# Edges taken as 400 rows of 125 and selected per target tile by one-hot matmuls, with marks whose compared index is innermost and ranks made in the loop

**Profiler page.** How to read it: one execution, slowest core, us unless ns; L and a number is a source line. 1 busy time by engine, 2 the same in 40 slices (tenths; PEclk the granted TensorE clock), 3 DMA queues, 4 the chain that set the end, 5 groups by cost and what they waited for, 6 DMA issues and landing times. The chain is left out here.

```text
span 2274.3 us, 31238 instructions
## 1 busy us (share of the span) xinstructions
PE 1810.5 (80%) x10515; PEld 1309.6 (58%) x10515; DVE 923.4 (41%) x1945; ACT 483.7 (21%) x1111; POOL 358.2 (16%) x430
## 2 busy tenths in 40 slices
PE   1598999986898565099991999999999925599991
PEld 1498999985898455066660444555544415366660
DVE  5755899985764153024436000001000046433334
ACT  1201888881110111011111100000000011122220
POOL 2100333320000001301111000000000000255550
PEclk9755999996999775599995999999999965799996
DMA  3100444440021600533316654344565325022226
GB/s 72 57 1 10 130 139 139 139 134 18 1 75 58 124 1 13 125 101 106 105 28 155 172 144 117 107 112 109 157 161 154 88 62 165 24 57 58 59 54 169
DMA packets 128140, 210.24 MB, mean 92 GB/s; under 512 B 36001, under 2 KB 104806, under 8 KB 127577
## 3 DMA queue, kind: packets, MB, share of 16 engines
q1 hardware_dynamic: 95442, 176.59, 28.9%
q0 software_dynamic: 27376, 26.54, 4.2%
q10 hardware_dynamic: 5212, 5.67, 0.9%
HBM read 140.97 MB, written 70.75 MB: 93 GB/s over the span
## 5 line engine op out<-in xcount | busy, mean ns | idle before, releaser
L1922 PE MATMUL bank_w<-strips_w,room_w 125*128 125x500 f32 (+1 forms) x700 | 269.2, 546 | 22.1 <-DVE room_w L1976 20.1
L1922 PE MATMUL bank_w<-strips_w,later_w 125*128 125x500 f32 (+1 forms) x700 | 264.1, 538 | 3.2 <-DVE aggT_w L1983 1.6
L1922 PEld LDWEIGHTS bank_w<-strips_w,room_w 125*128 125x128 f32 x700 | 128.4, 193 | 165.1 <-issue 144.5
L1922 PEld LDWEIGHTS bank_w<-strips_w,later_w 125*128 125x128 f32 x700 | 126.0, 190 | 141.7 <-issue 139.7
L708 DVE TENSOR_TENSOR hot_b<-hot_b,marks 125x1512 bf16<-125x1512 bf16 (+1 forms) x175 | 150.9, 863 | 23.1 <-DVE hot_b L701 0.5
L801 PE MATMUL p_cw<-hot_b 125*125 125x252 bf16 x625 | 152.6, 279 | 7.7 <-ACT h L756 3.5
L804 PE MATMUL p_cw<-hot_b 125*125 125x126 bf16 x1250 | 151.7, 221 | 0.0
L804 PEld LDWEIGHTS p_cw<-hot_b 125*125 125x125 bf16 x1250 | 146.5, 139 | 0.0
L737 POOL COPY degs_now<-marks 125x16 bf16 (+3 forms) x175 | 93.0, 532 | 333.2 <-PE p_cw L804 192.4
L1005 PE MATMUL p_agg<-xparts,counts 125*125 125x192 bf16 x1250 | 111.1, 251 | 14.4 <-PEq L63 14.4
L1005 PEld LDWEIGHTS p_agg<-xparts,counts 125*125 125x125 bf16 x1250 | 109.5, 141 | 14.7 <-issue 14.7
(11 more groups left out here) (402 smaller groups left out, 2730.7 us busy)
## 6 DMA issues: line engine op xcount, KB each, us to landing
strips_w<-weights_dram SPq DMA_DIRECT2D x50, 875.0 KB
strips_w<-weights_dram SPq DMA_DIRECT2D x50, 492.2 KB
weights_dram<-h SPq DMA_DIRECT2D x100, 218.8 KB
w_f<-in_L_ffn_w_dram SPq DMA_DIRECT2D x16, 1024.0 KB
weights_dram<-h SPq DMA_DIRECT2D x75, 164.1 KB
w_all<-in_L_ffn_W_dram SPq DMA_DIRECT2D x16, 512.0 KB
y_u<-results_dram SPq DMA_DIRECT2D x10, 560.0 KB
strips_w<-weights_dram SPq DMA_DIRECT2D x50, 101.6 KB
```

Source lines behind the costliest of these rows:

```text
L1922: mm = nc.tensor.matmul(bank[2 * c + f][:, 0:k * P], rows[:, s, f * 128:(f + 1) * 128], strips[:, n % RING, lo:lo + k * P], start=(s == 0) ...
```

**Old kernel.**

| what | value |
|---|---|
| time, median of 3 runs (lowest to highest) | 2272.19 us (2268.52 to 2273.0) |
| the profiled execution: time, span | 2276.41 us, 2274.3 us |
| busy over the span: PE, PE weight loads | 1810.5 us (80%), 1309.6 us (58%) |
| busy over the span: DVE, ACT, POOL | 923.4 us (41%), 483.7 us (21%), 358.2 us (16%) |
| mean granted clock of TensorE over the span | 0.867 of full speed |
| granted clock from 110 to 200 us of the span | 0.50 |
| `sort_edges`: first load issued | 2.90 us |
| the last copy of its banks into `g.marks` | begins at 210.59 us (5.56 us) |
| first work of `build_blocks` | 217.82 us |

**Computes.**

```python
o = jnp.argsort(dst, stable=True); src, dst = src[o], dst[o]          # E = 50000, ids below N = 3125
# layer 0 (three times, x_static; loops are edges from each node to itself)
deg = segment_sum(ones, col); dinv = rsqrt(max(deg, 1e-12))
out = segment_sum((h @ W)[row] * (dinv[row] * dinv[col])[:, None], col) + b
x_dyn_agg = segment_sum(x_conv[dst] * ew[src], src)
# layer 1 (twice)
deg = segment_sum(w, dst); dinv = where(deg > 0, rsqrt(deg), 0)
out = segment_sum((x @ W)[src] * (dinv[src] * w * dinv[dst])[:, None], dst) + b
```

**Change tried.** All of it is in `sort_edges`. The three arrays of edges are loaded once, as 100 partitions of 4 rows of 125 edges. The ids are made into tiles and local ids in this layout. For each target tile 18 rows are chosen by a one-hot `chosen` (4 matmuls of 100 x 450 for each of 7 fields). `hot`, `place` and `value` have the compared index innermost and each scalar stored twice, side by side, so that the matmuls' operands are contiguous. The ranks' running sum, which was made in a pass of its own with 25 matmuls behind it, is made step by step in the loop. GpSimd fills only the parts of `g.marks` that stay one. The core of the diff:

```diff
-        def windows(engine, mine):
-            engine.wait_ge(at_ready, 1)
-            for d in mine:
-                start = engine.value_load(at[0:1, d:d + 1], min_val=0, max_val=E - WIDTH)
-                for k, a in enumerate((g.src, g.dst)):
-                    engine.dma_start(raw_i[d:d + 1, k, :], a[bass.ds(start, WIDTH)][None, :]).then_inc(raw_in[k], 16)
-                engine.dma_start(raw[d:d + 1, 2, :], g.edge_weight[bass.ds(start, WIDTH)][None, :]).then_inc(raw_in[2], 16)
+                sp.dma_start(ids_i[:, 1, :], by_row(g.dst)).then_inc(dst_in, 16)
+                sp.dma_start(w[:], by_row(g.edge_weight)).then_inc(w_in, 16)
...
-                G.memset(field[:].rearrange("p f j d -> p (f j d)"), 0.0).then_inc(dummies, 1)
-                G.iota(slot_no[:], pattern=[[1, CAPACITY], [0, DP]], base=0, channel_multiplier=0,
-                       allow_small_or_imprecise_dtypes=True).then_inc(consts, 1)
-                G.memset(g.marks[:], 1.0).then_inc(dummies, 1)
+                for b, k in enumerate(GROUPS):
+                    G.memset(marks[:, :, BASES[b] * FOLD + 2 * FIELDS * k:(BASES[b] + k) * FOLD], 1.0).then_inc(ones_marked, 1)
...
+                for f, ready in ((SRC_TILE, tiles_ready), (DST_TILE, tiles_ready), (SRC, locals_ready), (DST, locals_ready),
+                                 (W0, weight_part), (W0 + 1, weight_part), (W0 + 2, weight_part)):
+                    pe.wait_ge(ready, f - W0 + 1 if ready is weight_part else 1)
+                    for b in range(B):
+                        mm = nc.tensor.matmul(bank[f][0:P, 0:JT], row_field[:, f, b, :], chosen[:, b, :], start=(b == 0),
+                                              stop=(b == B - 1))
+                    mm.then_inc(selected, 1)
...
-                for s in range(T):
-                    if s % 5 == 0:
-                        pe.wait_ge(earlier_ready, s // 5 + 1)
-                    mm = nc.tensor.matmul(bank[7][:, 0:COLS], ident16[:], earlier[:, s, :, :].rearrange("p j d -> p (j d)"),
-                                          start=(s == 0), stop=(s == T - 1))
...
-                        mm = nc.tensor.matmul(bank[b][0:P, at_col:at_col + P], place[:, j % 2, :, d],
-                                              value[:, j % 2, :, :, d], start=(j == 0 and at_col == 0), stop=True,
+                        mm = nc.tensor.matmul(bank[b][0:P, at_col:at_col + P], place[:, j % 2, d, 0:P],
+                                              value[:, j % 2, d, :, 0:T], start=(j == 0 and at_col == 0), stop=True,
...
-                for s in range(T):
-                    V.tensor_scalar(hot[:, s, :, :], bucket[:], float(s + 1), None, ALU.is_equal).then_inc(hot_ready, 1)
+                for a in range(J // SIX):
+                    now = slice(a * SIX, (a + 1) * SIX)
+                    m = SIX * T
+                    V.tensor_tensor(hot[:, now].rearrange("p j d (h z) -> p (j d) h z", z=2),
+                                    bucket[:, now].rearrange("p j d z -> p (j d) z")[:, :, None, :].to_broadcast(
+                                        [P, m, S2 // 2, 2]), iota_by(S2, m), ALU.is_equal).then_inc(hot_ready, 1)
...
+                def value_of(j):
+                    V.tensor_tensor(value[:, j % 2].rearrange("p d f (h z) -> p d f h z", z=2),
+                                    hot[:, j].rearrange("p d (f h z) -> p d f h z", f=1, z=2).to_broadcast(
+                                        [P, T, FIELDS, S2 // 2, 2]),
+                                    field[:, j, :, :, None, :].to_broadcast([P, T, FIELDS, S2 // 2, 2]),
+                                    ALU.mult).then_inc(pair_ready, 1)
...
+                def rank_of(j):
+                    V.tensor_tensor(prod[:, j % 2], earlier[:, j % 2], hot[:, j], ALU.mult).then_inc(dve_step, 1)
+                    if j + 1 < J:
+                        V.tensor_tensor(earlier[:, (j + 1) % 2], earlier[:, j % 2], hot[:, j], ALU.add).then_inc(dve_step, 1)
+                        step.count += 1
+                    step.count += 1
+                    dve.wait_ge(dve_step, step.count)
+                    V.tensor_reduce(rank[:, j, :], prod[:, j % 2], AX.X, ALU.add).then_inc(dve_step, 1)
+                    step.count += 1
+
+                def place_of(j):
+                    dve.wait_ge(dve_step, step.count)
+                    step(V.tensor_scalar_add(rank2[:, j % 2], rank[:, j, :, None].to_broadcast([P, T, 2]), 1.0))
+                    V.tensor_tensor(place[:, j % 2].rearrange("p d (h z) -> p d h z", z=2),
+                                    rank2[:, j % 2, :, None, :].to_broadcast([P, T, C // 2, 2]), iota_by(C, T),
+                                    ALU.is_equal).then_inc(pair_ready, 1)
...
-                for j in range(J):
+                for j in range(1, J):
+                    rank_of(j)
                     if j >= 2:
                         dve.wait_ge(pair_used, j - 1)
-                    V.tensor_tensor(place[:, j % 2], rank[:, None, j, :].to_broadcast([128, CAPACITY, DP]), slot_no[:],
-                                    ALU.is_equal).then_inc(pair_ready, 1)
-                    V.tensor_tensor(value[:, j % 2], hot[:, None, :, j, :].to_broadcast([128, FIELDS, T, DP]),
-                                    field[:, :, None, j, :].to_broadcast([128, FIELDS, T, DP]), ALU.mult).then_inc(pair_ready, 1)
+                    value_of(j)
+                    place_of(j)
+                    if j == 1:
+                        inverse_root(nc, dve, step, var, mean2, dif, rstd_ready)
```

More of the change, by code:

```diff
@@ L88, in sort_edges @@
 def sort_edges(nc, g):
+    ROWS, B = E // P, 4
+    Q = ROWS // B
+    S2, C = T + 1, P + 1
+    JT = J * T
+    SIX = 6
+    SRC, DST, W0, SRC_TILE, DST_TILE = 0, 1, 2, 5, 6
     with stage(nc) as (ctx, sem):
@@ L102, in sort_edges @@
[L102 to L109, removed]
@@ L110, in sort_edges @@
-        place, value = sb("place_a", [128, 2, CAPACITY, DP], BF16), sb("value_a", [128, 2, FIELDS, T, DP], BF16)
-        placed, total = sb("placed_a", [128, 1], F32), sb("total_a", [1, 2], F32)
+        ids_i, w = sb("ids_i", [Q, 2, B * P], I32), sb("w_a", [Q, B * P], F32)
+        ids, part = sb("ids", [Q, 2, B * P], F32), sb("part_a", [Q, 2, B * P], F32)
+        left = sb("left_a", [Q, B * P], F32)
+        row_field = sb("row_field", [Q, 7, B, P], BF16)
+        ahead, heads = sb("ahead", [Q, B, T], BF16), sb("heads", [Q, B], F32)
@@ new lines, in sort_edges @@
+        limits, row_no = sb("limits", [Q, T], F32), sb("row_no_a", [Q, B], F32)
+        tile_no, nth_row = sb("tile_no", [P, T], F32), sb("nth_row", [P, J], F32)
+        first, wanted = sb("first", [Q, T], F32), sb("wanted_a", [Q, J, T], F32)
+        chosen = sb("chosen", [Q, B, JT], BF16)
+        ones16, tri = sb("ones16", [128, 128], BF16), sb("tri_a", [P, P], BF16)
+        valid = sb("valid_a", [P, J, T], F32)
+        bucket, field = sb("bucket_a", [P, J, T, 2], BF16), sb("field_a", [P, J, T, FIELDS, 2], BF16)
@@ L112, in sort_edges @@
+        hot = sb("hot_a", [P, J, T, S2], BF16)
+        earlier, prod = sb("earlier", [P, 2, T, S2], BF16), sb("prod", [P, 2, T, S2], BF16)
+        rank, rank2 = sb("rank_a", [P, J, T], F32), sb("rank2_a", [P, 2, T, 2], BF16)
+        place, value = sb("place_a", [P, 2, T, C], BF16), sb("value_a", [P, 2, T, FIELDS, S2], BF16)
+        counts, placed, total = sb("counts_a", [P, J, T], F32), sb("placed_a", [P, 1], F32), sb("total_a", [1, 2], F32)
         x, stats, small = g.x_in, sb("stats0", [P, T, 6], F32), sb("small0", [P, 4, T], F32)
@@ L123, in sort_edges @@
+        weight_part, weight_left = sem("weight_part"), sem("weight_left")
+        chosen_ready, tiles_ready, locals_ready = sem("chosen_ready"), sem("tiles_ready"), sem("locals_ready")
+        selected, field_ready = sem("selected"), sem("field_ready")
+        bucket_read, hot_ready, based = sem("bucket_read"), sem("hot_ready_a"), sem("based")
+        pair_ready, pair_used = sem("pair_ready"), sem("pair_used")
         placed_ready, placed_sum = sem("placed_ready"), sem("placed_sum")
@@ L150, in _ @@
             def _(sp):
-                move(sp, dst_i, g.dst.rearrange("(p t) -> p t", p=P), dst_in)
+                sp.dma_start(ids_i[:, 1, :], by_row(g.dst)).then_inc(dst_in, 16)
+                sp.dma_start(w[:], by_row(g.edge_weight)).then_inc(w_in, 16)
                 move(sp, x, g.x.rearrange("(t p) d -> p t d", p=P), x_in)
[L153 to L156, removed]
+                for m in range(T // 5):
+                    now = slice(m * 5, (m + 1) * 5)
+                    sp.wait_ge(normal, (m + 1) * 5)
+                    move(sp, g.xn.rearrange("(t p) d -> p t d", p=P)[:, now, :], x[:, now, :], xn_out)
+                sp.wait_ge(xn_out, T // 5 * 32)
             @block.gpsimd
@@ L185, in _ @@
                 A = nc.scalar
-                windows(act, range(1, T, 2))
-                root(nc, act, small[:, 1, :], small[:, 3, :], var_ready, rstd_ready)
```

(125 more changed lines are left out.)

92 lines of the change are left out of this document (17 added, 75 removed).

**Forecast.** TensorE's strided matmuls bound the slot-filling loop, then DVE would. Second step near 41 us, plus 104 for 17 steps and 4, ends the last matmul near 149 instead of 210.4; 2272.2 - 62 gives 2210 us, range 2194 to 2232.

**After the run.** The edit saved 2.9% of the run time.

The kernel after takes 2204.70 us (median of 4 runs, 2200.67 to 2206.69) against 2270.99 us of the kernel before in the same comparison: a ratio of 0.9712, with a 95% interval of 0.9693 to 0.9732. The profiled execution has a span of 2202.5 us. The profiled execution of the kernel before took 2276.41 us, 5 us over that kernel's median, so the two spans differ by 71.8 us where the medians differ by 66.3.

The account below looks back on a forecast made before the run.

Parts of the forecast that it names:

- Work on the rows: Ahead of the loop: estimated 10 us of DVE work on the rows, from their landing at 5.6 us on.
- the buckets: Ahead of the slot-filling loop: estimated at 2 us.
- the first step with its waits: Start of the slot-filling loop: 8 us for first step and waits, so the second step starts near 41 us.
- VectorE take over the pace: Slot-filling loop: with contiguous operands DVE, not TensorE, sets the pace, at 5.9 to 6.4 us a step.
- two of 1.85 us: Loop step: `value` and `place` at 1.85 us for 3250 elements, if the doubled scalars keep that rate.
- The 0.8 us for a reduction: Loop step: a reduction of 650 elements, about 0.8 us, by 355 ns for 200.
- the small copy: Loop step: a small copy on DVE, 0.2 us.
- the two products of 650 elements: Loop step: two products of 650 elements on DVE, 0.5 to 0.75 us each.
- The 17 steps from the second on: Slot-filling loop: 17 steps take about 104 us, so the loop itself gains little.
- Its 144 ns: Loop's matmuls: contiguous operands take 72 ns at full clock, about 144 at half, 25 of them 3.6 us.
- the 10 us wait: Ahead of the loop: perhaps the 10.00 us of a 25-element operation goes with GpSimd's long fills.
- the rival: Loop: doubled patterns at the running sum's 752 ns for 650 elements, 10 us a step, 2287 us; slower had chance 0.03.

**Why the prediction was right, and what in it was off.**

**The outcome.** 2210 us were forecast, with a range of 2194 to 2232; 2204.70 us were measured, against 2270.99 before. The main cause is the work ahead of the slot-filling loop: its first `place` begins at 36.92 us instead of 93.96, which is 57.0 of the 68.7 us by which the stage ends sooner. With the strided reads put back into the new kernel, it still took 2215.29 us against 2267.79 of the old one in the same comparison, a ratio of 0.9775 where the whole change has 0.9712, and its loop ended 14.5 us later. So the contiguous operands carry some 14 us of the result as it stands.

**What the 57 us ahead of the loop are.** Six loads instead of 75 in the old kernel (of windows at fixed places, which leave some edges out) brought its loop forward by 17.6 us, from 93.96 to 76.3 us, its own length unchanged. The other 39.4 us were not run step by step; they are read from the timelines of that kernel and of the new one. `hot`, the one-hot marks of the source tiles, begins at 17.72 us instead of 40.96, 23.2 us sooner: the edges are prepared in front of the statistics of `x`, while in the old kernel with six loads VectorE took the loaded targets only at 32.12 us, after them. From the start of `hot` to the first step of the running sum it takes 17.2 us instead of 12.3, 4.9 more, with the statistics (8.2 us) now in between. From that step to the first `place` it takes 2.0 us instead of 23.1 (in the old kernel as it was, 93.96 - 70.46 = 23.5), since the separate pass for the ranks has gone: 21.0 us. The row where that pass begins in the old kernel:

```profile
70.46 13.33 DVE L320 TENSOR_TENSOR earlier<-earlier,hot_a 128x650 bf16<-128x650 bf16 x17
```

The forecast of this part held term by term. Work on the rows was put at 10 us and took 8.8 (7.10 to 15.93 us), the buckets 2 and 1.8, `hot` 7 and 6.3, the statistics of `x` 8 and 8.2, the first step with its waits 8 and 7.9. The rows landed at 7.10 us instead of 5.6, and the second step began at 40.09 us, where 41 was forecast.

**The loop was expected to gain little, and it gained 11.7 us.** The prediction had VectorE take over the pace at 5.9 to 6.4 us a step; the steps took 5.38 us. Its terms (two of 1.85 us, two of 0.5 to 0.75, 0.8 and 0.2) add up to 5.7 to 6.2, so 0.2 us of it is a slip of addition. The 0.8 us for a reduction does not follow in proportion from the row that it names (355 ns for 200 elements would be 1.15 us for 650), and no row is shown for the small copy; they took 0.83 and 0.20. The durations of one step in the trace add up to 5.65 us (0.49 + 0.49 + 0.83 + 1.84 + 0.20 + 1.80), and neighbouring instructions overlap: `value` starts 0.75 us after a reduction of 0.83 us began. The 0.5 to 0.75 us for each of the two products of 650 elements was too much at its upper end as well; they took 0.49.

That the total came so near is in part luck. The 17 steps from the second on were put at 104 us and took 98.6 (40.09 to 138.72 us). Of these, 91.5 are 17 times 5.38 us; the other 7 are 5.8 us of waits for GpSimd (below) and 1.7 us of the normalisation's small operations, for which the sum had no term. The step that was priced too high covered them.

**Why contiguous operands worth 50 us gave 11.7.** Contiguous reads alone, in the old kernel (of other values of the same tiles), cut the loop from 116.45 to 66.4 us and the time from 2267.79 to 2216.52: each matmul fell from about 250 to 117 ns at a granted clock of 0.50 (1.2 GHz) either way, so the prediction's mechanism was right. Its 144 ns was too much: it doubled the mean of a row of matmuls of other shapes at a clock of 1.00 (2.4 GHz), while 25 of the loop's own took 1.68 us at 1.00 and 2.93 at 0.50, 1.74 times as long.

In the new kernel most of this gain is given back. Without the ranks of steps 1 to 17 it took 2171.68 us, a ratio of 0.9582 to the old one, and its loop was 75.5 us long instead of 104.8: the 29.3 us are what moving the ranks into the loop costs, at 5.38 against 3.71 us a step, because VectorE has become the engine that sets the pace. Even so that loop is 9.1 us longer than the old one with contiguous reads. In the trace these are 5.9 us of waits for GpSimd (below) and 3.1 us of the normalisation's small operations; what else differs (a small copy in each step, one `value` made ahead of the loop, the last matmuls at the higher clock) nearly cancels. So 50.0 - 29.3 - 9.1 is the 11.7 us, within rounding. Contiguous reads without the rest of the change gave 51.3 us, and the rest without contiguous reads 52.5; together they give 66.3, not 104.

**Wrong: the 10 us wait as a source of gain.** The prediction counted, with a "perhaps", the 10.00 us that an operation on 25 elements took beside GpSimd's long fills. The wait is real: with the fills small and late it took 0.17 us. But the old kernel then took 2265.84 us against 2267.79, a ratio of 0.9996 (0.9984 to 1.0009). The 75 loads that it held back then began 11 us sooner, beside the load of `x`; `x` came 8.7 us later, the loads still moved at 26 GB/s, and the targets were taken at 47.16 us instead of 47.98. With six loads in place of the 75 the small and late fills gained nothing either: the loop ended at 193.5 us against 192.8. Whether the long fills would hold up the new kernel, where the edges no longer wait for `x`, was not run. The forecast of the loop's start did not depend on it.

**Wrong: the price of the rival.** The case for a slower kernel took 752 ns for 650 elements as the rate of the running sum, by the mean of its group. The median of these 17 operations is 499 ns; the view of that line in the old kernel (count, ns min/median/max, first and last start):

```profile
L320 DVE TENSOR_TENSOR earlier<-earlier,hot_a x17: 497/499/3386, 70.5 to 83.3; 128x650 bf16<-128x650 bf16 x17
```

The 17 together took 12.8 us, 4.3 more than 17 medians: one was held for 2.9 us (the maximum of 3386 ns) and 1.4 us fell on the first; both ran as GpSimd subtracted parts of `x` (from 68.81 and from 73.66 us, 3.2 to 3.4 us each). The same kind of wait stands in the new loop, in its timeline:

```profile
61.30 3.21 POOL L176 TENSOR_TENSOR left<-x_in,xparts 125x1600 f32<-125x1600 f32 x1 [56.08 <-ACT xparts L201]
...
61.58 4.58 DVE L330 TENSOR_TENSOR place_a<-rank_a,iota 125x3150 bf16<-125x3150 bf16 x1
...
66.14 3.50 POOL L179 TENSOR_TENSOR left<-left,xparts 125x1600 f32<-125x1600 f32 x1 [1.64 <-ACT xparts L204]
...
66.49 3.50 DVE L320 TENSOR_TENSOR earlier<-earlier,hot_a 125x650 bf16<-125x650 bf16 x1
```

`place` takes 4.58 us instead of 1.80 and the running sum 3.50 instead of 0.49, and each does most or all of its work after GpSimd's subtraction has ended: `place` ends at 66.16 us, 1.65 us after a subtraction that ends at 64.51, and the running sum at 69.99 us, 0.35 us after 69.64. So this is no new cost of the change: 4.3 us of it in the rank pass became 5.8 us in the loop. The Trainium skill says, on the page "SBUF — State Buffer", section "Who interferes with whom", that a VectorE instruction with two SBUF inputs contends with a GpSimd instruction that reads SBUF, and that the port pair they share is an exclusive lock; the trace agrees, with 4.58 against 1.80 us.

**Not settled.** Why 250 ns is the time of a strided matmul was not taken apart further: the runs show it at a clock of 0.50 over whole stretches, and none shows a long strided stretch at 1.00. The 39.4 us that the six loads do not explain were read from timelines and not run apart. The later stages were 2.7 us shorter in the profiled execution; nothing in the change acts there.

**What to carry to other kernels.**

Before pricing a faster inner loop, ask which engine takes over the pace and what the same change adds to that engine: operands worth 50 us of TensorE's time gave 11.7, since the ranks that moved into the loop cost 29 us there, on VectorE. Many loads of one row each can hold a stage at a small share of the DMA engines; loading whole arrays across partitions and selecting on TensorE took that wait off the path here, and let the edges be prepared while another load was still arriving. Read the median and the maximum beside a group's mean before using it as a rate: a wait for another engine can be counted in the instruction's busy time, as 10.00 us of an operation that takes 0.17.

**What the runs showed of the hardware that was not expected.**

- Matmuls of 125x125 bfloat16 operands took 250 ns when both operands were read at every 26th element and 117 ns when they were read in adjacent runs, both at a granted clock of 0.50. The Trainium skill, page "Advanced Engine Details and Errata", section "SBUF Cachelines", says that each access to another 16-byte line costs a penalty; an element at every 52 bytes is always on another line, and the trace agrees in direction, with 250 against 117 ns.
- 75 loads of one row of 9 KB to one partition each moved at 26 GB/s with the 16 DMA engines busy for a share of 0.07 (1.1 engines' time), though two queues issued them; where they were issued sooner, they moved no faster (26 GB/s) in the 7 us after the last issue, so the issuing did not set the rate. Each load was a single packet. Three transfers of 24 rows each were issued from 18.3 to 19.1 us in another run, and TensorE used the last of them from 26.61 us on.
- An operation of 25 elements on VectorE showed 10.00 us of busy time, all but 0.17 us of it a wait: it ended with GpSimd's fill of `marks` (18.1 us), and fell to 0.17 us when GpSimd's long operations came later. Its start was at 8.11 us, while GpSimd still made `slot_no`.
